# Taking the exponential twice from its PSUM bank, with two banks for the scores and three for the dense work

## The chip, the cores and the metric

The kernel runs on one core of a Trainium2 chip. The metric is the device time of one execution in microseconds (us). Engines: TensorE (PE, with PEld for its weight loads), VectorE (DVE), ScalarE (ACT), GpSimd (POOL), and SyncE (SP), which here only issues DMAs.

## What is computed

One layer of a vision transformer on 64 images in f32. The reference, cut to its lines:

```python
h = patches(x) @ W.T + b                       # 196 tokens of 768 -> 256, cls_tok ahead: 197 tokens
def attn(x):                                   # x is the layernorm of h
    q, k, v = silu(x @ Wq.T), silu(x @ Wk.T), silu(x @ Wv.T)    # 16 heads of 16
    q_dir, k_dir = q / (norm(q) + 1e-6), k / (norm(k) + 1e-6)
    scores = (q_dir @ k_dir.T) * (norm(q) * sq) * (norm(k) * sk)
    scores = where(tril, scores, -inf)
    return (softmax(scores) @ v) @ Wo.T
def ffn(x):
    y = square(relu(x @ W_fc.T)) @ W_proj.T
    mem = 0                                    # 5 steps, summed
    reset = mem > 1;  mem = 0.9 * mem + y - reset;  spike = mem > 1
    return sum(spikes) / 5
h = h + attn(layernorm(h))
out = h + ffn(layernorm(h))
```

## The kernel before

**Pairs and heads.** The 64 images are worked in 32 pairs. Dense steps (embedding, q and k, v, output projection, both ffn layers, and the transposes around the norms) work on the 2 x 197 = 394 tokens of a pair; attention works head by head: 16 heads of 2 images are 32 heads n for each pair. A head's score matrix is 197 x 197, cut into a tile of 128 x 197 and one of 69 x 69 (the mask leaves nothing else), side by side in 266 columns (PCOLS).

**One head.** `score` (L500, L502) writes the scores to a bank of family S, and `smax` (L798, L802) adds the mask in place and takes each row's maximum. When the 16 heads of an image are through, the maxima are turned, split in three bf16 parts and put as three more rows beside q. `st` (L521, L523, L525) then computes the transposed scores with the maximum subtracted and the mask added, into the bank of family T. `exp` (ScalarE, L693) reads the bank and writes the exponentials in f32 to `p32` in SBUF, and frees the bank. `p1` (ScalarE, L701) copies `p32` to f16 in `p1`. `p2` (VectorE, L813) writes the remainder `p32 - p1` in f16 to `p2`. `pv` (TensorE, L541 to L546) multiplies both f16 parts with v (kept in three bf16 parts) into a bank of family O. `o` (VectorE, L822) sums the parts for four heads at a time, and `o_div` (GpSimd, L934) divides. `p32`, `p1` and `p2` have two buffers each, used by n % 2.

**Waits around it.** `exp` of head n waits until `p2` of head n-2 has read `p32`, and for `st`. `p1` waits for `pv` of head n-2 and for `exp`. `pv` waits for `p2`. `st` waits until its bank is free.

**PSUM.** There are eight banks of 128 x 512 f32, split in families by `BANKS`: four for all dense steps (D), two for scores (S), one for the transposed scores (T), one for the outputs (O). `USES` names for each use the step that opens a bank and the step that frees it; there are 37 dense uses for each pair. `bank_uses` assigns them to the banks of a family in the order of the table below, and each step waits for its own bank.

**Order.** Each engine runs its steps in one fixed order. `STEPS_AT` gives each step of a pair a place in slots; 32 slots are a period, in which one pair enters and one leaves. `order()` sorts all places modulo 32, and the whole multiples say by how many periods a step lags: in one period the engines work on several pairs, for instance ffn of one pair beside the heads of the next and q and k of the one after that. An engine takes from this list the steps that are its own, so the places fix the order within an engine and nothing between engines; between them only semaphores count.

**Other steps that the text names.** L425 embedding, L435 and L457 transposes by TensorE, L467 q and k (`qk_mm`), L475 v, L489 `g_mm`, L554 `ot_mm` (turns the divided heads), evicted by L705 (`ot_out`), L564 `wo_mm`, L573 `ffn1_mm`, evicted by the relu L713, which GpSimd squares (L940), L584 `ffn2_mm`, read five times by the spike comparisons (L843, L846) with L851 as the last sum. L773, L784 and L789 are VectorE's steps on v, q and k, L779 the reciprocal of the norms (once for each pair), L925 (`part2_q`) the third bf16 part of q and k on GpSimd, and `rstd2` the 16 small operations of the second norm on GpSimd (L870 to L890). `restack` are the DMAs that bring the parts of q and k to the layout of the heads; head 0's score waits for all of them.

Of the kernel before, what the change touches and what calls it, by code (L numbers as in the profile page):

```python
# [65 lines left out]
def spike_thresholds():  # L66
# [31 lines left out]
    "load_x": (-52.486,),  # L98
    "embed_mm": (-33.284, -32.859, -32.132, -31.791, -29.992, -29.229),
    "embed_out": (-30.318, -28.657),  # L100
    "turn1_mm": (-28.220, -27.658),
    "turn1_out": (-27.535, -27.320),
    "stats1": (-27.496, -27.419),
    "rstd1": (-31.274,),
    "apply1": (-23.678, -23.623, -23.477, -23.186),
    "back1_mm": (-22.859, -22.818),
    "back1_out": (-21.558, -21.240),
    "qk_mm": (-21.280, -20.728, -20.024, -18.039),
    "tanh_qk": (-20.930, -20.257, -18.717, -17.424),
    "silu_qk": (-21.024, -19.292, -17.810, -17.159),  # L110
    "square": (-18.718, -18.047, -17.125, -16.153),
    "norm_mm": (-15.836,),
    "norm_out": (-14.828,),
    "over_norm": (-15.837, -15.020, -14.053, -13.964, -13.743, -13.370, -11.952, -11.867, -10.739, -10.701,
        -10.634),
    "recip": (-9.352,),
    "gate": (-6.784,),
    "g_mm": (-8.401, -7.986, -7.145, -4.021),
    "q_hat": (-8.837, -8.831, -6.105, -5.697),
    "part0_q": (-8.190, -7.849, -4.725, -3.335),  # L120
    "rest_q": (-6.021, -2.915, -2.373, 0.225),
# [2 lines left out]
    "restack": (-16.187, -12.770, -11.593, -11.363, -10.741, -9.573, -9.128, -7.829, -6.275, -5.825, -5.675,
        2.585),
    "v_mm": (-9.378, -7.331, -3.746, 0.070),
    "tanh_v": (-10.314, -5.889, -0.377, 0.974),
    "silu_v": (-7.890, -5.818, -0.485, 0.850),
    "part0_v": (-4.190, -2.902, -0.280, 7.835),
    "rest_v": (-4.463, -3.483, 6.787, 13.337),  # L130
    "part1_v": (-0.308, 16.567, 18.379, 20.803),
# [7 lines left out]
    "max_mm": (16.720, 35.399),
    "max1": (18.502, 35.367),  # L140
    "max_rest": (17.832, 34.363),
    "max2": (19.174, 36.532),
    "max3": (18.547, 31.225),
    "max_rows": (9.054, 36.010),
# [868 lines left out]
```

## Time and profile before

| | us |
|---|---|
| median of 3 runs | 2392.65 (2392.13 to 2393.26) |
| the profiled execution | 2393.18 |
| its span, first to last instruction | 2391.2 |
| mean granted clock of TensorE | 0.971 |

| engine | busy us | share of the span | instructions |
|---|---|---|---|
| TensorE | 2179.2 | 91% | 17024 |
| VectorE | 1952.8 | 82% | 7229 |
| ScalarE | 1509.0 | 63% | 4001 |
| GpSimd | 1237.0 | 52% | 2372 |

Busy is the time in which at least one instruction of the engine runs; matmuls overlap. A share over the whole span is a mean over stretches with different limits, so one period has to be looked at in pieces. A granted clock of 1.00 is 2.4 GHz and 0.5 is 1.2 GHz.

### The profile page before, as it was taken

The page shows a single profiled execution, that of the slowest core. Times are in us where ns is not written, and L with a number is a line of the kernel's source. Part 1 is how long each engine was busy: PE and PEld are TensorE (multiplying, and loading weights), DVE is VectorE, ACT ScalarE, POOL GpSimd, SP SyncE. Part 2 cuts the span into 40 slices and gives each one's busy share as a digit, 9 for nine tenths or more (in the row PEclk, how much of TensorE's full clock was granted, in tenths as well). Part 3 has the DMA queues.
Part 4 walks back from the last instruction along what each step waited for, and adds up shares of the span by engine and source line. Part 5 has one row for each costly group of instructions (what it writes and reads, how often), then busy time and mean ns, then how long its engine had stood idle before and what let it go on. Part 6 is the DMA issues. An engine that isn't in the chain of part 4 may idle for free.

```text
span 2391.2 us, 53159 instructions
## 1 busy us (share of the span) xinstructions
PE 2179.2 (91%) x17024; PEld 1421.4 (59%) x17024; DVE 1952.8 (82%) x7229; ACT 1509.0 (63%) x4001; POOL 1237.0 (52%) x2372
## 2 busy tenths in 40 slices
PE   4789999999999999999999999999999999999886
PEld 2456666666666666666666666666666666666554
DVE  3577888888888888888888888888888888888863
ACT  2467666666766666776666676666667666667552
POOL 2345455555555555545555655555564555565431
PEclk7679999999999999999999999999999999999988
DMA  3211222111122211122211112221121222111100
GB/s 116 72 52 48 65 69 69 49 53 60 49 69 70 66 50 46 56 62 70 70 55 47 59 49 70 70 69 49 51 61 49 70 70 59 47 55 49 49 9 14
DMA packets 73475, 138.08 MB, mean 58 GB/s; under 512 B 14064, under 2 KB 64240, under 8 KB 68848
## 3 DMA queue, kind: packets, MB, share of 16 engines
q1 hardware_dynamic: 73200, 134.69, 18.5%
q8 instruction: 138, 2.26, 0.4%
q14 instruction: 137, 1.12, 0.2%
HBM read 43.07 MB, written 12.91 MB: 23 GB/s over the span
## 4 chain that ended last, share of the span: by engine, by line
PE 59%; DVE 29%; issue 7%; ACT 4%; POOL 1%; ACTq 0%; DVEq 0%; POOLq 0%
PE bankD L573 15%; PE bankD L467 8%; PE bankD L425 6%; DVE p L813 6%; DVE cn L846 4%; PE bankD L584 3%; DVE bankS L802 3%; DVE th L789 3%; PE bankD L475 3%; PE bankS L502 3%; PE bankT L525 3%; PE bankT L523 2%; PE bankD L457 2%; PE bankD L564 2%; DVE cn L851 2%
## 5 line engine op out<-in xcount | busy, mean ns | idle before, releaser
L813 DVE TENSOR_TENSOR p<-p 128x266 f16<-128x266 f32 x1024 | 553.6, 546 | 146.8 <-ACT p L701 141.1
L693 ACT ACTIVATE p<-bankT 128x266 f32<-128x266 f32 x1024 | 397.4, 388 | 402.8 <-PE bankT L525 313.5
L701 ACT ACTIVATE p<-p 128x266 f16<-128x266 f32 x1024 | 423.6, 420 | 52.2 <-PE bankO L546 39.5
L802 DVE CUSTOM_DVE_ANT_0 bankS<-bankS,rowmask 128x197 f32<-128x197 f32 x1024 | 408.0, 398 | 0.0
L573 PE MATMUL bankD<-l2T,wfc 128*128 128x394 f32 x1024 | 394.6, 509 | 0.6 <-issue 0.6
L584 PE MATMUL bankD<-hs,wproj 128*128 128x394 f32 x1024 | 393.7, 508 | 0.0
L940 POOL TENSOR_TENSOR hs<-rr 128x394 f32<-128x394 f32 x256 | 220.0, 864 | 268.4 <-ACT rr L713 268.4
L425 PE MATMUL bankD<-x_sb,wtok 128*128 128x392 f32 x768 | 292.8, 506 | 8.3 <-DMA btok<-b_tok 8.3
L798 DVE CUSTOM_DVE_ANT_0 bankS<-bankS,rowmask 69x69 f32<-69x69 f32 x1024 | 232.5, 227 | 71.9 <-PE bankS L502 68.5
L525 PE MATMUL bankT<-keymask,eyeb 128*128 128x197 bf16 x1024 | 258.6, 253 | 0.0
L523 PE MATMUL bankT<-qst,kst 99*128 99x197 bf16 x1024 | 257.3, 251 | 0.0
L521 PE MATMUL bankT<-qst,kst 99*128 99x69 bf16 x1024 | 204.1, 199 | 52.0 <-ACT p L693 47.9
L925 POOL TENSOR_TENSOR part<-th,part 128x394 bf16<-128x394 f32 x128 | 120.3, 941 | 245.1 <-ACT part L675 245.1
L502 PE MATMUL bankS<-kst,qst 96*128 96x197 bf16 x1024 | 239.1, 253 | 0.0
L541 PE MATMUL bankO<-vst,p 128*128 128x51 bf16 x1024 | 192.8, 189 | 45.4 <-DVE p L813 43.3
L500 PE MATMUL bankS<-kst,qst 96*128 96x69 bf16 x1024 | 193.5, 200 | 41.3 <-DVE mx L802 37.4
L573 PEld LDWEIGHTS bankD<-l2T,wfc 128*128 128x128 f32 x1024 | 179.6, 193 | 85.3 <-issue 3.6
L584 PEld LDWEIGHTS bankD<-hs,wproj 128*128 128x128 f32 x1024 | 175.4, 190 | 82.2 <-issue 7.5
L467 PE MATMUL bankD<-lnT,wqk 128*128 128x394 f32 x512 | 200.7, 516 | 0.8 <-issue 0.8
L545 PE MATMUL bankO<-vst,p 69*128 69x51 bf16 x1024 | 190.7, 187 | 0.0
L546 PE MATMUL bankO<-vst,p 69*128 69x51 bf16 x1024 | 189.0, 186 | 0.0
L544 PE MATMUL bankO<-vst,p 128*128 128x51 bf16 x1024 | 188.9, 185 | 0.0
(109 smaller groups left out, 5725.4 us busy)
## 6 DMA issues: line engine op xcount, KB each, us to landing
qst<-part SPq DMA_DIRECT2D x192, 197.0 KB, 3.2
kst<-part SPq DMA_DIRECT2D x192, 197.0 KB, 3.0
x_sb<-x_t SPq DMA_DIRECT2D x32, 1176.0 KB, 5.4
out_t<-cn SPq DMA_DIRECT2D x32, 394.0 KB, 3.0
qst<-mp SPq DMA_DIRECT2D x192, 6.2 KB, 1.9
wfc<-w_fc SPq DMA_DIRECT2D x1, 1024.0 KB, 7.7
wproj<-w_proj SPq DMA_DIRECT2D x1, 1024.0 KB, 9.7
wtok<-w_tok SPq DMA_DIRECT2D x1, 768.0 KB, 4.1
```

The costliest lines, as they stand in the source:

```text
L425: mm = pe.matmul(psum_of("embed", m, p)[:, 0:2 * PATCHES], wtok[:, k, m * P:(m + 1) * P], x_sb[:, k, :], start=(k == 0), stop=(k == KC - 1))
L467: mm = pe.matmul(psum_of("qk", c, p)[:, 0:T2], wqk[:, k, c * P:(c + 1) * P], lnT[:, k, :], start=(k == 0), stop=(k == DC - 1))
L502: pe.matmul(s[:, TAIL:PCOLS], qst[b][0:KROWS, at, q0 + TAIL:q0 + TOK], kst[b][0:KROWS, k0:k0 + TOK], start=True, stop=True).then_inc(full_ ...
L523: pe.matmul(t[:, TAIL:PCOLS], kst[b][:, k0:k0 + P], qst[b][:, at, q0:q0 + TOK], start=False, stop=False, skip_group_check=True)
L525: pe.matmul(t[:, 0:TOK], eyeb[:, :], keymask[:, :], start=False, stop=True, skip_group_check=True).then_inc(full_of("st", n, p), 1)
L573: mm = pe.matmul(psum_of("ffn1", f, p)[:, 0:T2], wfc[:, k, f * P:(f + 1) * P], l2T[:, k, :], start=(k == 0), stop=(k == DC - 1))
L584: mm = pe.matmul(psum_of("ffn2", m, p)[:, 0:T2], wproj[:, f, m * P:(m + 1) * P], hs[:, f, :], start=(f == 0), stop=(f == FC - 1))
L693: act.activation(p32[:, n % 2, :], psum_of("st", n, p)[:, 0:PCOLS], ACT.Exp).then_inc(free_of("st", n, p), 1)
L701: act.activation(p1[:, n % 2, 0:PCOLS], p32[:, n % 2, :], ACT.Copy).then_inc(s_p1, 1)
L798: dve.tensor_tensor_reduce(out=head, in0=head, in1=rowmask[0:TAIL, 0:TAIL], scale=1.0, scalar=2 * NEG, op0=ALU.add, op1=ALU.max, accum_out ...
L802: dve.tensor_tensor_reduce(out=tail, in0=tail, in1=rowmask[:, TAIL:PCOLS], scale=1.0, scalar=2 * NEG, op0=ALU.add, op1=ALU.max, accum_out= ...
L813: dve.tensor_tensor(p2[:, n % 2, 0:PCOLS], p32[:, n % 2, :], p1[:, n % 2, 0:PCOLS], ALU.subtract).then_inc(s_p2, 1)
```

## The change

The buffer `p32` is gone. ScalarE takes the exponential of a head twice from the T bank: the step `exp` (now `exp_half`) writes it in f16 to `p1`, the step `p1` (now `exp_full`) writes it in f32 back to the same bank. VectorE's `p2` subtracts `p1` from the bank and frees it. `exp_half` waits for `pv` of head n-2 and for `st`; `exp_full` waits for nothing of its own; `pv` waits for the bank to be freed by `p2`. Family T gets two banks, and the dense family D three in place of four. `STEPS_AT` is new in all its places. The diff, with eleven of the table's entries (the others change in the same way):

```diff
@@ STEPS_AT @@
...
-    "part2_q": (-4.476, -1.920, -1.705, -0.868),
-    "score": (3.907, 4.615, 6.086, 6.433, 7.196, 7.775, 8.671, 8.861, 9.695, 10.169, 11.121, 11.248, 13.938,
-        14.127, 14.448, 16.255, 16.892, 17.507, 17.661, 18.510, 21.010, 21.576, 21.758, 23.010, 25.925,
-        27.731, 29.819, 31.055, 31.997, 32.415, 33.219, 34.412),
-    "st": (21.294, 22.751, 23.408, 25.707, 29.138, 29.301, 30.904, 32.059, 32.193, 33.587, 33.750, 35.298,
-        35.691, 36.680, 37.321, 38.219, 38.516, 39.714, 40.732, 41.181, 42.571, 42.775, 43.524, 45.843,
-        46.260, 46.820, 47.693, 48.277, 48.684, 49.876, 51.037, 52.250),
-    "exp": (21.255, 22.352, 23.568, 26.455, 28.397, 28.945, 31.680, 32.348, 33.124, 33.598, 33.993, 35.352,
-        36.821, 37.628, 37.942, 37.998, 40.097, 40.313, 41.867, 42.586, 42.944, 43.374, 45.274, 46.572,
-        47.108, 48.278, 48.393, 49.595, 49.899, 52.093, 52.187, 52.815),
-    "p1": (21.903, 22.475, 26.581, 27.387, 30.248, 30.997, 32.188, 33.289, 33.540, 33.953, 34.818, 35.689,
-        37.584, 37.760, 38.705, 38.986, 40.247, 41.823, 42.075, 42.887, 43.629, 44.458, 46.092, 47.732,
-        48.139, 49.388, 49.531, 49.745, 50.937, 52.119, 52.212, 53.597),
-    "p2": (23.528, 23.817, 26.846, 27.707, 29.314, 31.961, 32.252, 32.731, 32.921, 33.506, 33.679, 36.199,
-        36.982, 38.072, 39.681, 39.960, 40.328, 41.247, 41.575, 42.162, 43.548, 45.036, 46.385, 46.910,
-        47.382, 48.330, 48.826, 49.740, 50.095, 50.818, 52.842, 54.576),
-    "pv": (24.932, 25.083, 29.231, 29.438, 31.400, 32.077, 33.340, 33.729, 34.104, 35.080, 35.824, 36.695,
-        38.024, 38.248, 38.548, 39.333, 40.863, 41.525, 42.690, 43.609, 45.660, 46.106, 46.334, 47.196,
-        48.374, 48.620, 48.652, 50.085, 50.599, 51.299, 51.442, 54.155),
-    "ot_mm": (47.668, 57.516),
-    "ot_out": (54.922, 56.450),
-    "turn2_mm": (62.181, 62.294),
-    "rstd2": (62.871,),
...
...
+    "part2_q": (-3.764, -2.159, 4.501, 5.216),
+    "score": (4.170, 6.140, 7.059, 7.377, 7.515, 7.872, 8.277, 10.644, 10.758, 11.421, 13.018, 13.074, 14.426,
+        14.819, 15.169, 15.395, 16.947, 17.408, 17.730, 17.867, 20.388, 22.918, 23.199, 24.110, 25.317,
+        26.094, 27.562, 30.363, 32.699, 32.710, 32.753, 32.959),
+    "st": (21.410, 22.983, 23.734, 24.568, 26.485, 27.140, 29.181, 30.809, 31.892, 32.331, 33.406, 34.213,
+        34.674, 35.228, 37.530, 37.745, 39.247, 39.293, 40.670, 42.728, 43.606, 44.734, 45.448, 45.957,
+        47.219, 47.875, 48.892, 49.069, 49.500, 49.756, 51.852, 52.785),
+    "exp": (21.600, 23.728, 24.734, 25.762, 27.785, 28.197, 30.473, 31.757, 32.535, 32.748, 34.748, 35.146,
+        36.241, 37.071, 38.370, 38.734, 39.436, 39.540, 42.866, 43.289, 43.926, 44.882, 45.910, 46.785,
+        47.399, 48.383, 48.849, 49.372, 50.271, 51.386, 52.069, 53.386),
+    "p1": (23.400, 23.754, 25.093, 26.135, 27.950, 30.447, 31.253, 31.783, 32.768, 32.853, 34.906, 35.186,
+        37.418, 37.486, 38.642, 38.804, 39.595, 40.117, 42.910, 43.510, 44.595, 45.534, 46.256, 46.916,
+        47.744, 48.776, 48.929, 50.253, 51.560, 51.957, 52.112, 53.555),
+    "p2": (22.021, 23.917, 26.137, 28.018, 29.273, 30.742, 30.872, 31.363, 32.521, 33.639, 35.070, 35.652,
+        37.153, 38.236, 38.730, 39.207, 40.314, 42.045, 43.607, 43.729, 44.418, 45.801, 46.814, 47.173,
+        48.212, 48.920, 49.308, 50.466, 50.721, 51.398, 52.064, 52.923),
+    "pv": (23.007, 25.838, 26.517, 26.779, 28.020, 30.732, 31.933, 32.162, 32.754, 33.518, 34.488, 34.850,
+        37.354, 37.489, 39.245, 39.357, 42.405, 42.554, 43.604, 44.620, 45.301, 46.806, 47.138, 47.503,
+        48.711, 49.130, 49.613, 49.851, 51.784, 52.736, 53.376, 53.581),
+    "ot_mm": (53.549, 56.688),
+    "ot_out": (55.222, 56.595),
+    "turn2_mm": (59.643, 59.955),
+    "rstd2": (65.373,),
...
@@ -190,7 +189,7 @@
 H_BUFS = 3
 
 
-BANKS = {"D": 4, "S": 2, "T": 1, "O": 1}
+BANKS = {"D": 3, "S": 2, "T": 2, "O": 1}
 USES = {"embed": ("D", [("embed_mm", 0, "embed_out", 0), ("embed_mm", 3, "embed_out", 1)]),
         "turn1": ("D", [("turn1_mm", m, "turn1_out", m) for m in range(2)]),
         "back1": ("D", [("back1_mm", m, "back1_out", m) for m in range(2)]),
@@ -206,7 +205,7 @@
         "ffn2": ("D", [("ffn2_mm", 4 * m, "spikes", 6 * m + STEPS - 1) for m in range(2)]),
         "s": ("S", [("score", n, "smax", n) for n in range(SLOTS)]),
         "max": ("S", [("max_mm", i, "max_rest", i) for i in range(2)]),
-        "st": ("T", [("st", n, "exp", n) for n in range(SLOTS)]),
+        "st": ("T", [("st", n, "p2", n) for n in range(SLOTS)]),
         "o": ("O", [("pv", 4 * g, "o", g) for g in range(8)])}
 
 
@@ -287,7 +286,6 @@
         mx = sb("mx", [P, 2, 2, HEADS])
         mr = sb("mr", [HEADS, TOK])
         mp = sb("mp", [HEADS, 3, TOK], BF16)
-        p32 = sb("p32", [P, 2, PCOLS])
         p1 = sb("p1", [P, 2, PWIDE], F16)
         p2 = sb("p2", [P, 2, PWIDE], F16)
         o17 = sb("o17", [P, 2, 2, 4, OW])
@@ -323,7 +321,7 @@
         s_tv, s_v1, s_rv, s_v2, s_v3 = sem("tanh_v"), sem("v_part1"), sem("v_rest"), sem("v_part2"), sem("v_part3")
         s_stack = sem("stack_in")
         s_m1, s_m2, s_m3, s_mrow = sem("max_part1"), sem("max_part2"), sem("max_part3"), sem("max_rows_in")
-        s_p1, s_p2, s_pv = sem("p_part1"), sem("p_part2"), sem("pv_done")
+        s_p1, s_pv = sem("exponentials"), sem("pv_done")
         s_rd, s_ot = sem("denominators_inverted"), sem("heads_divided")
         s_hs = sem("ffn_hidden")
         s_cn, s_ow, s_out = sem("count_steps"), sem("out_ready"), sem("out_stored")
@@ -531,7 +529,7 @@
                 if n == 0:
                     pe.wait_ge(s_v2, 4 * (p + 1))
                     pe.wait_ge(s_v3, 4 * (p + 1))
-                pe.wait_ge(s_p2, SLOTS * p + n + 1)
+                wait_freed(pe, "st", n, p)
                 if hh == 0:
                     wait_free(pe, "o", g, p)
                 o0 = psum_of("o", g, p)[:, hh * VW:(hh + 1) * VW]
@@ -685,20 +683,16 @@
                 wait_freed(act, "max", img, p)
                 act.activation(mp[:, 1, :], mr[:, :], ACT.Copy).then_inc(s_m2, 1)
 
-            def exp(p, b, n):
-
-                if SLOTS * p + n > 1:
-                    act.wait_ge(s_p2, SLOTS * p + n - 1)
-                wait_full(act, "st", n, p)
-                act.activation(p32[:, n % 2, :], psum_of("st", n, p)[:, 0:PCOLS],
-                               ACT.Exp).then_inc(free_of("st", n, p), 1)
-
-            def part1(p, b, n):
+            def exp_half(p, b, n):
 
                 if SLOTS * p + n > 1:
                     act.wait_ge(s_pv, SLOTS * p + n - 1)
-                wait_freed(act, "st", n, p)
-                act.activation(p1[:, n % 2, 0:PCOLS], p32[:, n % 2, :], ACT.Copy).then_inc(s_p1, 1)
+                wait_full(act, "st", n, p)
+                act.activation(p1[:, n % 2, 0:PCOLS], psum_of("st", n, p)[:, 0:PCOLS], ACT.Exp)
+
+            def exp_full(p, b, n):
+                act.activation(psum_of("st", n, p)[:, 0:PCOLS], psum_of("st", n, p)[:, 0:PCOLS],
+                               ACT.Exp).then_inc(s_p1, 1)
 
             def ot_out(p, b, img):
                 wait_full(act, "ot", img, p)
@@ -718,7 +712,7 @@
                 "back1_out": lambda p, b, k: back_out(p, k, "back1", lnT),
                 "tanh_qk": tanh_qk, "square": square, "norm_out": norm_out, "tanh_v": tanh_v, "part0_v": part0_v,
                 "part1_v": part1_v, "part0_q": part0_q, "part1_q": part1_q, "max1": max1, "max2": max2,
-                "exp": exp, "p1": part1, "ot_out": ot_out, "turn2_out": lambda p, b, k: turn_out(p, k, "turn2"),
+                "exp": exp_half, "p1": exp_full, "ot_out": ot_out, "turn2_out": lambda p, b, k: turn_out(p, k, "turn2"),
                 "apply2": lambda p, b, t: apply(p, t, nw2, s_ln2, s_nt2),
                 "back2_out": lambda p, b, k: back_out(p, k, "back2", l2T),
                 "relu": relu})
@@ -810,8 +804,8 @@
 
             def part2(p, b, n):
                 dve.wait_ge(s_p1, SLOTS * p + n + 1)
-                dve.tensor_tensor(p2[:, n % 2, 0:PCOLS], p32[:, n % 2, :], p1[:, n % 2, 0:PCOLS],
-                                  ALU.subtract).then_inc(s_p2, 1)
+                dve.tensor_tensor(p2[:, n % 2, 0:PCOLS], psum_of("st", n, p)[:, 0:PCOLS], p1[:, n % 2, 0:PCOLS],
+                                  ALU.subtract).then_inc(free_of("st", n, p), 1)
 
             def heads_out(p, b, g):
```

## Rows read from the trace of the kernel before

**Rows 1.** The page: its head, and TensorE to GpSimd's busy time.

```profile
span 2391.2 us, 53159 instructions
...
PE 2179.2 (91%) x17024; PEld 1421.4 (59%) x17024; DVE 1952.8 (82%) x7229; ACT 1509.0 (63%) x4001; POOL 1237.0 (52%) x2372
```

**Rows 2.** The page, the chain that ended last, by engine.

```profile
PE 59%; DVE 29%; issue 7%; ACT 4%; POOL 1%; ACTq 0%; DVEq 0%; POOLq 0%
```

**Rows 3.** Timeline of VectorE: start, length, line; two reciprocals in a row.

```profile
1229.91 2.60 DVE L779 RECIPROCAL th<-th 32x394 f32<-32x394 f32 x1
...
1300.40 2.60 DVE L779 RECIPROCAL th<-th 32x394 f32<-32x394 f32 x1
```

**Rows 4.** Windows of one period: start:end, length, busy per engine, granted clock, DMA share, GB/s.

```profile
1200.50:1217.00 16.50, 16.49 (x147) 11.32 (x145) 12.51 (x56) 13.70 (x38) 8.47 (x12) 1.00 0.00 1
1217.00:1233.00 16.00, 14.30 (x108) 8.87 (x106) 14.81 (x44) 7.40 (x22) 11.62 (x17) 1.00 0.22 78
1233.00:1241.00 8.00, 7.58 (x47) 4.64 (x48) 7.42 (x25) 4.72 (x13) 1.46 (x4) 1.00 0.30 77
1241.00:1251.00 10.00, 8.61 (x58) 5.31 (x56) 9.96 (x33) 5.14 (x13) 5.14 (x8) 1.00 0.37 103
1251.00:1271.00 20.00, 19.52 (x178) 13.50 (x179) 15.92 (x74) 15.91 (x43) 12.09 (x37) 1.00 0.21 63
```

**Rows 5.** Groups by form, whole run: busy us, mean ns | idle before, releasers.

```profile
L813 DVE TENSOR_TENSOR p<-p 128x266 f16<-128x266 f32 x1024 | 553.6, 546 | 146.8 <-ACT p L701 141.1
L701 ACT ACTIVATE p<-p 128x266 f16<-128x266 f32 x1024 | 423.6, 420 | 52.2 <-PE bankO L546 39.5
L802 DVE CUSTOM_DVE_ANT_0 bankS<-bankS,rowmask 128x197 f32<-128x197 f32 x1024 | 408.0, 398 | 0.0
L693 ACT ACTIVATE p<-bankT 128x266 f32<-128x266 f32 x1024 | 397.4, 388 | 402.8 <-PE bankT L525 313.5 <-DVE p L813 81.4
...
L784 DVE SCALAR_TENSOR_TENSOR th<-bankD,s 128x394 f32<-128x394 f32 x128 | 69.5, 563 | 25.9 <-PE bankD L489 25.9
...
L773 DVE SCALAR_TENSOR_TENSOR v<-tv,bankD 128x256 f32<-128x256 f32 x64 | 26.4, 412 | 1.4 <-ACT tv L647 1.4
```

**Rows 6.** Single lines of VectorE: shortest/median/longest ns, first and last start.

```profile
L813 DVE TENSOR_TENSOR p<-p x1024: 387/439/1165, 111.1 to 2340.6; 128x266 f16<-128x266 f32 x171
...
L851 DVE SCALAR_TENSOR_TENSOR cn<-cn,h x64: 562/571/1032, 241.9 to 2387.8; 128x394 f32<-128x394 f32 x64
...
L846 DVE SCALAR_TENSOR_TENSOR cn<-bankD,cn x256: 556/560/571, 239.1 to 2387.2; 128x394 f32<-128x394 f32 x128
```

**Rows 7.** VectorE's groups by form in the window 1217 to 1251.

```profile
L813 DVE TENSOR_TENSOR p<-p 128x266 f16<-128x266 f32 x12 | 7.6, 648 | 0.1
```

**Rows 8.** Timeline at 1224.5, GpSimd and VectorE.

```profile
1224.55 0.87 POOL L879 TENSOR_TENSOR th<-th 32x394 f32<-32x394 f32 x1
...
1224.57 1.16 DVE L813 TENSOR_TENSOR p<-p 128x266 f16<-128x266 f32 x1
```

**Rows 9.** TensorE's waits in 1200.5 to 1271: us, times, longest.

```profile
PE bankT L521 <- ACT p L693: 1.3, 3, 0.5
PE bankO L541 <- DVE p L813: 1.2, 2, 0.7
```

**Rows 10.** Timeline, TensorE and ScalarE: qk's second matmuls and ffn1's relus.

```profile
1205.96 1.51 PE L467 MATMUL bankD<-lnT,wqk 128*128 128x394 f32 x4
...
1206.18 0.49 ACT L713 ACTIVATE rr<-bankD 128x394 f32<-128x394 f32 x1
...
1208.28 0.49 ACT L713 ACTIVATE rr<-bankD 128x394 f32<-128x394 f32 x1
```

**Rows 11.** Timeline: the turn of the divided heads, and its eviction.

```profile
1214.71 0.54 PE L554 MATMUL bankD<-eyef,ot 128*128 128x128 f32 x4
...
1232.92 0.48 ACT L705 ACTIVATE oT<-bankD 128x394 f32<-128x394 f32 x1
```

**Rows 12.** Timeline of GpSimd: the last part2_q of the pair.

```profile
1256.39 0.94 POOL L925 TENSOR_TENSOR part<-th,part 128x394 bf16<-128x394 f32 x1
```

More of the change, by code:

```diff
@@ L97 @@
 STEPS_AT = {
[L98 to L121, printed above, removed]
@@ L122 @@
-    "part1_q": (-3.758, -1.018, -0.874, 0.399),
-    "part2_q": (-4.476, -1.920, -1.705, -0.868),
[L124 to L131, printed above, removed]
@@ L139 @@
[L139 to L144, printed above, removed]
[3 rows of a table removed]
-    "exp": (21.255, 22.352, 23.568, 26.455, 28.397, 28.945, 31.680, 32.348, 33.124, 33.598, 33.993, 35.352,
[12 rows of a table removed]
-    "o_div": (28.312, 32.965, 38.078, 46.683, 47.594, 56.865, 58.058, 58.756),
-    "ot_mm": (47.668, 57.516),
-    "ot_out": (54.922, 56.450),
-    "wo_mm": (58.348, 60.967),
-    "residual": (60.402, 60.619),
@@ L166 @@
-    "turn2_mm": (62.181, 62.294),
-    "turn2_out": (62.763, 62.897),
-    "stats2": (61.885, 62.247),
-    "rstd2": (62.871,),
-    "apply2": (66.004, 66.458, 66.484, 66.517),
-    "back2_mm": (67.523, 67.634),
-    "back2_out": (67.832, 68.016),
-    "ffn1_mm": (68.629, 68.992, 69.635, 70.425, 72.330, 72.830, 77.652, 78.582),
-    "relu": (69.287, 69.708, 73.758, 74.055, 75.219, 77.181, 77.685, 80.289),
-    "square_relu": (66.848, 67.283, 70.173, 71.175, 73.088, 73.132, 76.514, 79.291),
-    "ffn2_mm": (80.427, 81.339, 82.188, 83.136, 84.112, 85.375, 86.965, 88.024),
@@ L177 @@
-    "spikes": (85.116, 85.308, 85.433, 85.570, 86.124, 86.220, 88.460, 89.900, 89.956, 90.004, 90.505, 90.981),
-    "store": (99.672,),
+    "load_x": (-61.364,),
+    "embed_mm": (-36.141, -34.515, -33.615, -31.999, -31.643, -31.285),
+    "embed_out": (-31.056, -29.326),
+    "turn1_mm": (-29.558, -28.898),
+    "turn1_out": (-28.379, -27.823),
+    "stats1": (-26.965, -26.877),
+    "rstd1": (-24.391,),
+    "apply1": (-23.538, -23.284, -22.856, -22.551),
+    "back1_mm": (-22.498, -21.755),
@@ new lines @@
+    "back1_out": (-22.229, -22.070),
+    "qk_mm": (-20.606, -19.928, -18.699, -18.541),
+    "tanh_qk": (-20.305, -19.501, -18.169, -17.627),
+    "silu_qk": (-19.816, -19.663, -18.405, -17.392),
+    "square": (-20.064, -18.760, -17.130, -16.870),
+    "norm_mm": (-16.652,),
+    "norm_out": (-15.797,),
+    "over_norm": (-16.291, -15.198, -14.966, -14.957, -14.873, -14.236, -13.978, -11.360, -11.319, -11.224,
+        -10.945),
+    "recip": (-10.787,),
+    "gate": (-4.150,),
+    "g_mm": (-9.005, -8.217, -8.002, -6.192),
@@ new lines @@
+    "q_hat": (-8.590, -7.689, -7.434, -5.912),
+    "part0_q": (-8.092, -5.805, -2.468, -1.612),
+    "rest_q": (-6.103, -2.792, -2.434, -1.953),
+    "part1_q": (-5.779, -2.219, -0.993, 0.032),
+    "part2_q": (-3.764, -2.159, 4.501, 5.216),
+    "restack": (-15.501, -13.578, -10.220, -9.824, -5.988, -5.623, -5.216, -2.057, 0.329, 0.526, 1.185, 6.568),
+    "v_mm": (-9.148, -7.270, -5.306, -1.574),
+    "tanh_v": (-8.406, -6.155, -4.088, 0.681),
+    "silu_v": (-8.737, -5.610, -1.744, 0.425),
@@ new lines @@
+    "part0_v": (-7.435, -4.262, -0.735, 4.639),
+    "rest_v": (-0.575, 9.731, 11.737, 12.933),
+    "part1_v": (-1.210, 11.581, 13.834, 17.996),
+    "part2_v": (11.077, 11.273, 15.139, 22.602),
+    "score": (4.170, 6.140, 7.059, 7.377, 7.515, 7.872, 8.277, 10.644, 10.758, 11.421, 13.018, 13.074, 14.426,
+        14.819, 15.169, 15.395, 16.947, 17.408, 17.730, 17.867, 20.388, 22.918, 23.199, 24.110, 25.317,
+        26.094, 27.562, 30.363, 32.699, 32.710, 32.753, 32.959),
+    "smax": (6.507, 6.764, 7.366, 7.984, 8.927, 9.534, 11.039, 11.298, 12.101, 12.223, 12.603, 12.718, 14.408,
+        15.535, 16.198, 16.461, 17.113, 18.024, 18.629, 19.384, 20.489, 23.312, 23.733, 25.627, 27.108,
+        29.445, 30.077, 31.900, 32.630, 33.482, 34.622, 34.814),
@@ new lines @@
+    "max_mm": (17.333, 34.393),
+    "max1": (17.698, 35.447),
+    "max_rest": (18.380, 36.001),
+    "max2": (18.940, 35.856),
+    "max3": (20.111, 38.199),
+    "max_rows": (11.924, 42.515),
[3 rows of a table added]
+    "exp": (21.600, 23.728, 24.734, 25.762, 27.785, 28.197, 30.473, 31.757, 32.535, 32.748, 34.748, 35.146,
[12 rows of a table added]
+    "o_div": (29.723, 39.550, 43.630, 45.151, 46.285, 56.690, 59.210, 60.032),
+    "ot_mm": (53.549, 56.688),
+    "ot_out": (55.222, 56.595),
+    "wo_mm": (58.089, 58.347),
+    "residual": (60.523, 61.025),
@@ new lines @@
+    "turn2_mm": (59.643, 59.955),
+    "turn2_out": (61.713, 62.199),
+    "stats2": (61.724, 61.990),
+    "rstd2": (65.373,),
+    "apply2": (66.166, 66.268, 66.537, 66.664),
+    "back2_mm": (66.262, 66.313),
+    "back2_out": (67.204, 67.594),
+    "ffn1_mm": (67.379, 67.863, 70.873, 71.589, 71.843, 72.689, 77.005, 78.811),
+    "relu": (69.563, 71.058, 72.918, 73.242, 73.732, 75.278, 78.221, 79.976),
+    "square_relu": (71.990, 72.088, 72.674, 73.639, 74.835, 75.262, 77.736, 79.344),
+    "ffn2_mm": (80.705, 81.718, 82.876, 82.893, 84.422, 84.910, 86.895, 87.611),
@@ L179 @@
+    "spikes": (83.631, 83.938, 84.435, 84.712, 85.101, 87.673, 89.572, 89.768, 90.119, 90.308, 90.524, 92.252),
+    "store": (107.645,),
 }
```

4 lines of the change are left out of this document (removed), and 2 rows, old and new, of the table STEPS_AT.

## The prediction, made before the result was known

> **What bounds the kernel now.** I read the page's first part, then the chain that ended last, then one period of the steady part on all engines, and then looked for the instructions of the changed lines in it. The profiled span is 2391.2 us and the profiled run took 2393.2 us, 0.5 us above the median of the runs shown (2392.65). [rows 1] TensorE is busy for 91% of it and VectorE for 82%, and neither is simply the bound: the chain is TensorE for 59% and VectorE for 29%. [rows 1, 2] The work repeats once for each pair of images. The reciprocal of the norms, one for each pair, starts at 1229.91 and again at 1300.40, so a period is 70.5 us, and there are 32. [rows 3] Cut into stretches, one period has two kinds of time. From 1251 to 1217 of the next period (36.5 us) TensorE is busy 19.52 of 20 and 16.49 of 16.5 us, and VectorE has slack: TensorE sets the pace. From 1217 to 1251 (34 us) it is VectorE's: it is busy 14.81 of 16, 7.42 of 8 and 9.96 of 10 us, and TensorE idles 1.70 + 0.42 + 1.39 = 3.5 us there, of 4.0 us in the whole period. [rows 4] ScalarE is busy 46.9 of 70.5 us and has room nearly everywhere. TensorE's clock is at its upper level, 2.4 GHz (1.00), through the period. [rows 4]
>
> **VectorE's difference (L813).** It takes 546 ns on average, but its median is 439 and it goes from 387 to 1165: it is not a slow operation, it is one that is sometimes held up. [rows 5, 6] In the stretch 1217 to 1251 its 12 executions average 648 ns, [rows 7] while L846 never takes over 571 ns anywhere, though most of its executions fall in the same stretch of each period. [rows 6] L813 has both inputs in SBUF, L846 has one in PSUM. At 1224.55 GpSimd starts a tensor op of 0.87 us, and the L813 that starts beside it at 1224.57 takes 1.16 us. [rows 8] So with the exponential read from the ST bank I expect the long ones to disappear. The new duration comes from rows with a PSUM input: 563 ns for 394 columns (L784) and 412 for 256 (L773) give 1.09 ns a column, and 412 + 10 x 1.09 = 423 ns for 266. [rows 5] The ends are 387 (the shortest now) and 546 (nothing gained); I take 423, which two rows of the same kind enclose. Over 1024 executions this is 126 us less of VectorE, 3.9 us a period. Only what lies in VectorE's stretch is on the path: 12 x (648 - 423) = 2.7 us a period. The rest lies beside TensorE's work and is hidden. What is late next is TensorE, which has 3.5 us of idle to give in that stretch, so it does not cap the 2.7, but the waits won't all line up: I take 2.2.
>
> The Trainium skill speaks partly against this (VectorE: DVE Perf Modes, section "The TRN2 errata"): a VectorE instruction with its source in PSUM has a fixed part of 120 cycles, against 58 with its source in SBUF, that is 65 ns more. By that rule, an estimate, L813 would go from 387 to 452 ns, and the gain on the path would be 12 x (648 - 452) = 2.35 in place of 2.7 us, some 10 us less over the run. The trace doesn't bear the rule out: L851, with both inputs in SBUF, is 562 ns at its shortest, and L846, with one in PSUM, is 556, for the same 394 columns. [rows 6]
>
> **ScalarE's pair (L693, L701).** The first exponential now writes f16 into p1 (388 ns for the same read and as many columns), so it costs what it cost. [rows 5] The second replaces a copy of 420 ns that read SBUF; it reads and writes PSUM. No row shows ScalarE writing PSUM. From below the nearest is L693 (388), which reads PSUM; from above, L802 shows that VectorE's in-place work on a bank takes 398 ns for 197 columns where the PSUM rows above would give 412 - 59 x 1.09 = 348, 50 ns more, hence 438. [rows 5] I take 388, 32 ns less than now, 1 us a period of ScalarE, and nothing of it on the path. The second exponential waits for nothing that its neighbour has not waited for; it needed L693's semaphore before. Its cover is ScalarE's 23.6 us of slack a period.
>
> **Waits that go and come.** exp waited for the difference of two heads before (81.4 us of ScalarE's idle in the run); that wait goes with p32. [rows 5] It now waits for the pv of two heads before, which the copy waited for until now (39.5 us). [rows 5] The wait moves ahead by one instruction: queued behind it on ScalarE are both exponentials of the head and whatever evictions follow (relu above all, for which ffn1's banks wait). In the new table exp stands 0.9 slots behind that pv on average where it stood 0.5 behind, so I put the cost at 0 to 1.2 us a period (39.5 / 32) and take 0.1. The ST bank: TensorE idles 1.3 us a period for L693 to free the one bank, [rows 9] and the next st can be written only when exp is done. With two banks, each held until the difference, that wait should go. At most 1.3 us, but two of the three waits fall in VectorE's stretch, where the time is already counted; I take 0.4. The 1.2 us that pv waits for L813 [rows 9] is part of the 2.2 above.
>
> **The dense pool from four banks to three.** What hides it: four are rarely needed at once. One place where they are: when qk's second matmuls start at 1205.96, two of ffn1's banks still wait for their relus of 1206.18 and 1208.28 and qk's first bank is open as well. [rows 10] With three banks that qk would wait until the first relu has read, at 1206.67: 0.7 us, in a stretch where TensorE sets the pace. From the tables in the diff, I laid each use from its first matmul to its last reader over the 32 slots: in the new one four or more overlap over 8.0% of the slots, 5.6 us of 70.5. That is the upper end of the cost; the lower is below nothing, as the new order shortens the holds. The largest: ot's bank is opened at 1214.71 and read by the eviction at 1232.92, 18 us; [rows 11] its table places are 7.3 slots apart before and 1.7 after, 12 us less of one bank. The mean of banks open falls from 2.04 to 1.96. I take +0.4 us. The rest of the new order moves nearly every step by a slot or so; the steps keep their engines, sizes and DMAs. One move is larger: the last two part2_q on GpSimd go from slots -1.7 and -0.9 to 4.5 and 5.2, both behind the 16 small operations of rstd2, where only the last was (it starts at 1256.39), [rows 12] and the restack of them on SyncE's queue and then score 0 wait for it. That puts one more operation of 0.94 us between turn2, on which rstd2 rests, and score 0; TensorE's own order puts 8.2 slots between these two in place of 5.7, 5.5 us more. I cost it at nothing; without that cover it is 0.9 us a period.
>
> **The sum.** -2.2 - 0.4 + 0.1 + 0.4 = -2.1 us a period, to 68.4. I count 31 of 32 periods, since the first runs at the lower clock: -65 us. 2393 - 65 = 2328 us.
>
> **Rivals.**
> 1. *TensorE is late next at once.* It is 94% busy in the period, and the 4.0 us of idle are pieces of under 1 us [rows 4, 9]; if the faster difference only turns into waits for the next matmul, a third of it stays: -0.7 us, 2371 us. For: the chain is TensorE for 59%. Against: in VectorE's stretch TensorE idles 3.5 us. 0.15.
> 2. *No change*: L813 is as long as before because p1 is still in SBUF and the long ones came from something else, or gains and bank waits cancel. 2393 us. Against it is L846. 0.08.
> 3. *Slower, by the dense banks.* TensorE stops for the fourth bank in its own stretch. The place is ffn1 and qk behind relus that are late, as at 1205.96. It decides from 2.1 + 0.4 = 2.5 of the 5.6 us on (45% of the overlap). At three quarters, 4.2 us, it gives -2.1 - 0.4 + 4.2 = +1.7 us, 2446 us; at all of it +3.1 us, 2489 us. For: the pool is shared by 37 uses a period and the order is strict. Against: the shorter holds. 0.17.
> 4. *More than forecast.* The whole idle of TensorE, 4.0 us a period, goes: -128 us, 2265 us. 0.10, as the faster difference also lets VectorE free banks sooner.
>
> **How the numbers follow.** Forecast 2328 us with 0.50. Rivals 1 and 4 are faster too: 0.75 faster. Within 0.2% (which is about what a measurement of this kernel can tell from no change) 0.08, slower 0.17. The range has to leave out no more than 0.2: from 2265, all of TensorE's idle gone, to 2405, which takes in rivals 1 and 2 and the first part of 3. Cases above 2405 hold 0.14, below 2265 some 0.04.
>
> **What would show it.** L813 with mean and median near 423 ns and no execution over 600; if its mean stays over 500, the step on SBUF inputs is wrong. ScalarE's two lines at 388 each; the second over 440 would break the bound. No waits of TensorE's st for ScalarE. The reciprocals 68.4 us apart. TensorE's idle in the dense lines (L467, L573, L425), which is now near nothing, tells whether three banks are enough: over 2.5 us a period it makes rival 3. If VectorE is no longer full over any 10 us and the period hasn't moved, it is rival 1.

## The result and the profile after

| | before | after |
|---|---|---|
| median, us | 2392.39 (2391.36 to 2393.26, 4 runs) | 2286.62 (2285.05 to 2291.28, 4 runs) |
| ratio | | 0.9561, 95% interval 0.9545 to 0.9578 |
| profiled span, us | 2391.2 | 2283.1 |

The change saves 106 us, 4.4%. I forecast 65 us (2328 us, range 2265 to 2405): the direction and the range held, the size was short by 41 us. The page after, head, busy times and chain, beside [rows 1, 2]:

```profile
span 2283.1 us, 52137 instructions
...
PE 2133.2 (93%) x17024; PEld 1397.4 (61%) x17024; DVE 1787.6 (78%) x7228; ACT 1468.9 (64%) x4001; POOL 1109.3 (49%) x2372
...
PE 69%; DVE 16%; ACT 5%; DMA 4%; issue 3%; POOL 2%; SPq 0%; ACTq 0%; DVEq 0%
```

VectorE is busy 165 us less, and its part of the chain falls from 29% to 16%. GpSimd does the same instructions in 128 us less: it was held up beside VectorE as well. TensorE's busy time fell by 46 us with the same 17024 matmuls, so busy wasn't all work; this matters below. DMA is new in the chain, with 4%.

The changed lines, by form, beside [rows 5] (line 691 writes p1 in f16, 694 is the second exponential, 807 the difference), and then the difference alone with its shortest, median and longest, beside [rows 6]:

```profile
L691 ACT ACTIVATE p<-bankT 128x266 f16<-128x266 f32 x1024 | 398.9, 390 | 462.2 <-PE bankT L523 342.9
L807 DVE TENSOR_TENSOR p<-bankT,p 128x266 f16<-128x266 f32 x1024 | 429.9, 428 | 143.5 <-ACT bankT L694 135.2
...
L694 ACT ACTIVATE bankT<-bankT 128x266 f32<-128x266 f32 x1024 | 384.1, 384 | 0.0
```

```profile
L807 DVE TENSOR_TENSOR p<-bankT,p x1024: 359/429/439, 105.6 to 2232.2; 128x266 f16<-128x266 f32 x171
```

The difference takes 428 ns on average and never over 439; before it was 546 and up to 1165. The period, by two reciprocals in a row, is 67.3 us where it was 70.5 [rows 3] (31 x 3.16 us are 98 us), and its windows answer to [rows 4]:

```profile
1247.66 2.59 DVE L773 RECIPROCAL th<-th 32x394 f32<-32x394 f32 x1
...
1314.99 2.59 DVE L773 RECIPROCAL th<-th 32x394 f32<-32x394 f32 x1
```

```profile
1201.00:1243.00 42.00, 40.14 (x351) 26.74 (x349) 30.44 (x149) 31.92 (x89) 24.71 (x53) 1.00 0.23 70
1243.00:1257.50 14.50, 13.42 (x103) 8.39 (x101) 13.96 (x41) 5.99 (x17) 4.88 (x9) 1.00 0.01 3
1257.50:1268.00 10.50, 10.33 (x66) 6.65 (x67) 10.20 (x38) 7.32 (x19) 3.94 (x8) 1.00 0.28 71
```

VectorE's stretch shrank from 34 to 25 us; in the other 42 us it is busy only 30.4.

### The profile page after: what moved, and what is told of

It reads as the page before. It is cut to its first block, busy times and chain, and to the rows that moved or that the text cites. A ratio compares the mean times of both kernels' runs of the same rounds, so it can differ in the third digit from the quotient of the medians.

```text
span 2283.1 us, 52137 instructions
## 1 busy us (share of the span) xinstructions
PE 2133.2 (93%) x17024; PEld 1397.4 (61%) x17024; DVE 1787.6 (78%) x7228; ACT 1468.9 (64%) x4001; POOL 1109.3 (49%) x2372
## 3 DMA queue, kind: packets, MB, share of 16 engines
q14 instruction: 129, 1.06, 0.2%
## 4 chain that ended last, share of the span: by engine, by line
PE 69%; DVE 16%; ACT 5%; DMA 4%; issue 3%; POOL 2%; SPq 0%; ACTq 0%; DVEq 0%
PE bankD L571 14%; PE bankD L582 10%; PE bankD L423 9%; PE bankD L465 8%; PE bankD L562 4%; DMA kst<-part 4%; DVE th L773 4%; DVE cn L840 3%; PE bankT L523 3%; PE bankD L473 3%; PE bankT L521 3%; PE bankS L500 3%; DVE p L807 2%; ACT bankT L694 2%; PE bankD L433 2%
## 5 line engine op out<-in xcount | busy, mean ns | idle before, releaser
L691 ACT ACTIVATE p<-bankT 128x266 f16<-128x266 f32 x1024 | 398.9, 390 | 462.2 <-PE bankT L523 342.9
L807 DVE TENSOR_TENSOR p<-bankT,p 128x266 f16<-128x266 f32 x1024 | 429.9, 428 | 143.5 <-ACT bankT L694 135.2
L694 ACT ACTIVATE bankT<-bankT 128x266 f32<-128x266 f32 x1024 | 384.1, 384 | 0.0
L582 PE MATMUL bankD<-hs,wproj 128*128 128x394 f32 x1024 | 381.4, 500 | 0.0
L571 PE MATMUL bankD<-l2T,wfc 128*128 128x394 f32 x1024 | 379.2, 503 | 0.8 <-issue 0.8
L934 POOL TENSOR_TENSOR hs<-rr 128x394 f32<-128x394 f32 x256 | 214.8, 844 | 250.8 <-ACT rr L707 250.0
L582 PEld LDWEIGHTS bankD<-hs,wproj 128*128 128x128 f32 x1024 | 180.1, 190 | 85.0
L498 PE MATMUL bankS<-kst,qst 96*128 96x69 bf16 x1024 | 195.5, 199 | 27.8 <-DMA kst<-part 14.4
```

Source lines behind the costliest of these rows:

```text
L571: mm = pe.matmul(psum_of("ffn1", f, p)[:, 0:T2], wfc[:, k, f * P:(f + 1) * P], l2T[:, k, :], start=(k == 0), stop=(k == DC - 1))
L582: mm = pe.matmul(psum_of("ffn2", m, p)[:, 0:T2], wproj[:, f, m * P:(m + 1) * P], hs[:, f, :], start=(f == 0), stop=(f == FC - 1))
L691: act.activation(p1[:, n % 2, 0:PCOLS], psum_of("st", n, p)[:, 0:PCOLS], ACT.Exp)
L694: act.activation(psum_of("st", n, p)[:, 0:PCOLS], psum_of("st", n, p)[:, 0:PCOLS], ACT.Exp).then_inc(s_p1, 1)
L807: dve.tensor_tensor(p2[:, n % 2, 0:PCOLS], psum_of("st", n, p)[:, 0:PCOLS], p1[:, n % 2, 0:PCOLS], ALU.subtract).then_inc(free_of("st", n, ...
```

## The experiments

Every kernel has its own runs of the kernel before on the same chip (2392 to 2394 us). The four runs of one kernel spread over 13 us in the widest cases (the first kernel below, and the one with a wait between the exponentials), so a difference of a few us between two kernels of this list is not told from none.

**The SBUF input, undone in the changed kernel.** Theory A is that the input from PSUM is the gain, theory B the order.

```diff
-                act.activation(psum_of("st", n, p)[:, 0:PCOLS], psum_of("st", n, p)[:, 0:PCOLS],
+                act.activation(p32[:, n % 2, :], psum_of("st", n, p)[:, 0:PCOLS],
...
-                dve.tensor_tensor(p2[:, n % 2, 0:PCOLS], psum_of("st", n, p)[:, 0:PCOLS], p1[:, n % 2, 0:PCOLS],
+                dve.tensor_tensor(p2[:, n % 2, 0:PCOLS], p32[:, n % 2, :], p1[:, n % 2, 0:PCOLS],
```

> The changed kernel with one thing undone: the second exponential is written to an SBUF tile p32 (two buffers) and VectorE subtracts from it there, so its difference has two SBUF inputs again; order, banks and semaphores are those of the changed kernel, and the ST bank is still held until the difference. Theory A (the gain is that the difference has one SBUF input and is no longer held up beside GpSimd): the difference's mean goes from 428 back to over 500 ns, its longest over 1000, and the time is between 2340 and 2392 us, that is at least half of the 106 us is lost. Theory B (the gain is the new order and the second ST bank): the difference gets slower in the same way, but the time stays within 15 us of 2287.

2343.1 us (ratio 0.979, 0.9764 to 0.9817): 56 of the 106 us are lost, so theory A at its lower end. The difference in this kernel, by form, and alone with its shortest, median and longest:

```profile
L808 DVE TENSOR_TENSOR p<-p 128x266 f16<-128x266 f32 x1024 | 537.6, 533 | 146.2 <-ACT p L695 133.4
```

```profile
L808 DVE TENSOR_TENSOR p<-p x1024: 359/435/1214, 106.2 to 2282.5; 128x266 f16<-128x266 f32 x171
```

Its shortest is the 359 ns of the changed kernel and its median 435 against 429. The place of the input costs next to nothing by itself; only the long executions come and go. Laid against GpSimd's instructions in the trace, 318 of the 1024 executions overlap none of them: these average 430 ns and none takes over 442. All 262 executions over 600 ns overlap one. In the kernel before it is the same: 308 overlap none (433 ns on average, 441 at most), and all 221 over 600 ns overlap one. In the changed kernel 678 overlap one and average 426 ns. So the long executions need both, two SBUF inputs and GpSimd at work beside them.

**One input in the kernel before.** The other side of the same question: old order, old banks, every wait kept. The subtraction is left out.

```diff
-                dve.tensor_tensor(p2[:, n % 2, 0:PCOLS], p32[:, n % 2, :], p1[:, n % 2, 0:PCOLS],
-                                  ALU.subtract).then_inc(s_p2, 1)
+                dve.tensor_reduce(p2[:, n % 2, 0:PCOLS], p32[:, n % 2, :].unsqueeze(2),
+                                  AX.X, ALU.max).then_inc(s_p2, 1)
```

> The kernel before, order and banks unchanged, with the difference replaced by a VectorE reduction over an axis of length one that reads p32 alone and writes p2: the subtraction is left out, the number of columns and every wait stay. It has one SBUF input. Theory A: no execution over 600 ns, mean near 430, and the time falls by at least the 65 us of my sum, 2287 to 2328 us. Theory B: mean near 430 as well, but at most 25 us faster, since the old order sets the pace.

2340.7 us (0.9781, 0.9765 to 0.9798), 52 us faster. That lies between the two expectations, 13 us short of A's. The cause is as A has it:

```profile
L813 DVE TENSOR_REDUCE p<-p x1024: 381/423/434, 110.8 to 2289.4; 128x266 f16<-128x266 f32 x171
```

This input is in SBUF too, but it is the only one, and nothing takes over 434 ns. GpSimd's busy time falls here too, from 1237.0 to 1133.6 us. So it is two SBUF inputs, not SBUF, that hold the instruction up. (This run also changes the operation, from a subtraction to a reduction; the changed kernel, with the same subtraction and one SBUF input, has no long execution either.) By the means, the old order takes 126 us from VectorE's difference (546 to 423 ns) and 52 us show in the time, 41%; the new order takes 108 us (533 to 428 ns) and 56 us show, 52%.

**Order and banks under the old code.**

> The kernel before with the new order and the new split of the banks (three dense, two ST), but its own code: exponential to p32, copy to p1, difference of two SBUF tiles, the ST bank freed by the exponential. Theory A: as slow as the kernel before or nearly, 2350 to 2400 us. Theory B: under 2320 us.

2370.9 us (0.9908, 0.9893 to 0.9923): 22 us faster, within what A expects. The order and the banks together gain 22 us without the new code.

**The banks alone.**

```diff
-BANKS = {"D": 4, "S": 2, "T": 1, "O": 1}
+BANKS = {"D": 3, "S": 2, "T": 2, "O": 1}
```

> The kernel before with only the banks split anew (three dense, two ST); order and code unchanged, the ST bank is freed by the exponential. My sum gave -0.4 us a period for the second ST bank and, with the old table, up to +2.5 us (four or more dense uses overlap over 3.6% of its slots) for the lost dense bank, half of which I expect: 2393 to 2440 us, near 2405. If dense banks don't matter, 2380.

2539.7 us (1.0616, 1.06 to 1.0632): 147 us slower, far over my upper end of 2440. TensorE's waits in this kernel, pv's for the difference and then those for the dense banks (us in the run, times, longest):

```profile
PE bankO L541 <- DVE p L813: 59.6, 97, 1.5
PE bankD L573 <- ACT rr L713: 29.7, 29, 1.3
PE bankD L467 <- DVE s L767: 26.0, 29, 0.9
PE bankD L489 <- DVE th L784: 23.4, 29, 0.8
...
PE bankD L475 <- DVE th L784: 20.1, 32, 0.7
...
PE bankD L573 <- DVE s L767: 14.9, 29, 0.5
PE bankD L457 <- ACT lnT L623: 13.8, 29, 0.5
PE bankD L425 <- ACT nt L612: 13.5, 29, 1.0
...
PE bankD L554 <- DVE th L784: 9.6, 29, 0.3
...
PE bankD L435 <- ACT l2T L623: 6.2, 27, 0.2
```

They are nine small waits for dense banks in nearly every period, 157 us in all, and none of them is in the list of the kernel before. That this is near the 147 us lost is no balance: TensorE's idle time in the run grew by only 108 us (from 212 to 320), since other waits shrank beside the nine, and its busy time grew by 43 us with the same matmuls. The changed kernel, with three banks and the new order, has one such wait, wo's matmul that waits until q_hat has read its bank:

```profile
PE bankD L562 <- DVE th L778: 20.0, 29, 0.7
```

The second ST bank, by contrast, did what I expected of it: TensorE's wait for the exponential (48 us over the run before, 1.3 us in the period shown) [rows 9] is 0.5 us here. (In the changed kernel, which holds the bank until the difference, TensorE waits 8.6 us in the run for that.)

**One long hold shortened.** The kernel above with ot_mm moved.

```diff
-    "ot_mm": (47.668, 57.516),
+    "ot_mm": (53.549, 57.516),
```

> e3 (old order and code, three dense and two ST banks, 2540 us) with one number changed: the first turn of the divided heads, ot_mm, moves from slot 47.7 to 53.5, where the new order has it, so its dense bank is held for 1.4 slots in place of 7.3. If that long hold is what the lost bank collides with, some 12 us of one bank a period come free and most of the 147 us of e3 come back: 2400 to 2460 us. If the collisions are those of ffn1 and qk behind late relus, which this doesn't touch, it stays over 2500 us.

2520.8 us (1.0537, 1.0521 to 1.0552). It brings back 19 of 147 us and stays over 2500 us, as expected if the collisions lie elsewhere; the first expectation missed by far. Even the 19 us don't look like the dense bank's. The waits for dense banks are what they were to within 0.4 us each; what fell is pv's wait for the difference, from 59.6 us in the kernel above:

```profile
PE bankO L541 <- DVE p L813: 42.0, 106, 1.5
```

So the long hold of ot, whose shortening I had named as what covers the lost bank, shows no part in it. Moving ot_mm also changes which heads' matmuls stand before and behind it on TensorE, and pv's wait moved with that. The collisions are the nine places above.

**The copy turned into an exponential.** The kernel with new order, new banks and old code (2370.9 us), with the copy replaced.

```diff
                 act.activation(p32[:, n % 2, :], psum_of("st", n, p)[:, 0:PCOLS],
-                               ACT.Exp).then_inc(free_of("st", n, p), 1)
+                               ACT.Exp)
...
-                wait_freed(act, "st", n, p)
-                act.activation(p1[:, n % 2, 0:PCOLS], p32[:, n % 2, :], ACT.Copy).then_inc(s_p1, 1)
+                act.activation(p1[:, n % 2, 0:PCOLS], psum_of("st", n, p)[:, 0:PCOLS], ACT.Exp).then_inc(s_p1, 1)
```

> e6 (new order and banks, old code, 2371 us) with one step changed: the copy of p32 to p1 becomes a second exponential read from the ST bank, so it no longer waits for the first one and no longer reads SBUF; the bank is now held until the difference. The exponential to p32 still comes first and still waits for the difference of two heads before, not for pv. e2 (2343 us) differs from this only in which of the two comes first and in where that wait stands. Theory C (28 us between e6 and e2 come from the copy's wait for the exponential just ahead of it): 2335 to 2350 us. Theory D (they come from the place of the waits, or from the free SBUF buffer p32): 2365 to 2375 us.

2345.3 us (0.9795, 0.9779 to 0.9812): 26 us faster, and 2 us from the first kernel of this list, in which the pv wait stands ahead of both; both kernels' runs spread wider than that. TensorE's waits around the heads, first with the copy, then with the second exponential:

```profile
PE bankO L540 <- DVE p L812: 61.1, 106, 2.6
```

```profile
PE bankT L520 <- DVE p L810: 30.2, 37, 1.0
...
PE bankO L540 <- DVE p L810: 23.2, 40, 2.7
```

pv's wait for the difference falls by 38 us. In exchange st now waits 30 us in the run for its bank, which is held until the difference. So where the pv wait stands is worth little, and replacing the copy is worth 26 us, net of the longer hold. I had priced it at nothing.

**A wait between the exponentials.** The changed kernel, with a semaphore that the second exponential waits for and the first sets.

```diff
+                act.wait_ge(s_half, SLOTS * p + n + 1)
                 act.activation(psum_of("st", n, p)[:, 0:PCOLS], psum_of("st", n, p)[:, 0:PCOLS],
```

> The changed kernel with a semaphore between the two exponentials of a head: the second waits until the first has ended, as the copy did before the change. Nothing else differs. Theory C: 15 to 30 us slower than the changed kernel, 2302 to 2317 us. Theory D, and my prediction, which priced this wait at nothing: within 5 us of 2287.

2302.4 us (0.9631, 0.9611 to 0.9651): 16 us slower. ScalarE's timeline, first of the changed kernel, then with the wait (start, length, line, idle before):

```profile
1244.29 0.39 ACT L691 ACTIVATE p<-bankT 128x266 f16<-128x266 f32 x1 [2.26 <-PE bankT L523]
1244.58 0.39 ACT L694 ACTIVATE bankT<-bankT 128x266 f32<-128x266 f32 x1
```

```profile
1243.22 0.39 ACT L691 ACTIVATE p<-bankT 128x266 f16<-128x266 f32 x1 [2.26 <-PE bankT L523]
1243.65 0.38 ACT L695 ACTIVATE bankT<-bankT 128x266 f32<-128x266 f32 x1
```

Without the wait the second starts 0.29 us after the first, while that still runs; with it, 0.43 us. The 0.14 us are paid once for each head whose exponentials stand side by side, on the way from st to pv. In both traces these are 460 of the 1024 heads (starts under 0.5 us apart), so 64 us of delay, of which 16 show in the time. ScalarE sat idle for 2.26 us just before: it has slack, and the pair is on the path all the same, as ScalarE idles there because it waits for st.

**The load of x.** The chain of the changed kernel in one period (start, us, what):

```profile
1205.98 0.33 SPq L382
...
1206.36 7.39 DMA kst<-part
...
1213.80 0.21 PE bankS L498
```

L382 is the load of x (1176 KB). In the old table it stands at slot 11.5, in the new one at 2.6, ahead of the last restack, which is then issued behind it and takes 7.4 us where the median of its kind is 3.1. It does so in every period from the third on: 5.6 to 7.5 us, with most near 6. Head 0's score waits for it, its weight load in nearly every period and its matmul in ten:

```profile
PE bankS L498 <- DMA kst<-part: 14.4, 10, 5.0
```

```profile
PEld bankS L498 <- DMA kst<-part: 30.7, 30, 5.2
```

```diff
-    "load_x": (-61.364,),
+    "load_x": (-56.000,),
```

> The changed kernel with the DMA that loads x moved from slot 2.6 to slot 8.0 of SyncE's order, behind the last restack of k (slot 6.6). In the trace of the changed kernel the last restack is issued right behind the load of 1176 KB and takes 7.4 us to land, and head 0's score waits for it; DMA is 4% of the chain, 2.8 us a period. Theory E (this wait is on the path): the restack lands in about 3 us, and the time falls by 25 to 80 us, 2207 to 2262 us. Theory F (another wait takes its place at once, as TensorE has other work there): under 10 us.

2271.2 us (0.9492, 0.9478 to 0.9506): 15 us faster than the changed kernel, the fastest kernel of this study. Both expectations missed (25 to 80, under 10): the wait was on the path, but the 4% that the chain gave it were 91 us. The list of waits was the better guide: 14.4 us of TensorE's idle in the changed kernel, 3.7 us (one wait) in this one. Moving the load back to slot 13.1, behind the rows of the maxima too, gives nothing more, 2271.2 us (0.949, 0.9475 to 0.9506):

> The changed kernel with the load of x moved further back than in e4 (2271 us), to slot 13.1, behind the rows of the maxima and the store as well. In e4's trace the rows of the maxima are issued 4.5 us behind the load, and TensorE's st waits 8 us in the run for them. If the load slows them, this gives another 0 to 10 us, 2260 to 2271 us; if x then comes late for the embedding at slot 27.9, or nothing else hangs on it, 2271 us or more.

**Restack still earlier.** The 2271 us kernel with GpSimd's last part2_q ahead of rstd2.

```diff
-    "part2_q": (-3.764, -2.159, 4.501, 5.216),
+    "part2_q": (-3.764, -2.159, 0.300, 1.100),
...
-        ... 1.185, 6.568),
+        ... 1.185, 2.000),
```

> The kernel of the run before with GpSimd's last two part2_q moved from slots 4.5 and 5.2 to 0.3 and 1.1, ahead of rstd2 and its 16 small operations (slot 1.4), and the last restack from 6.6 to 2.0. If score 0 still waits for the parts of k and not only for the DMA behind the load, this gives up to 2 us a period more, 60 us; if rstd2 is what ffn1 waits for, its 1.9 us of delay costs as much. I expect between 20 us faster and 10 us slower than the run before.

2400.7 us (1.0032, 1.0019 to 1.0045): 129 us slower than without it, where I expected at most 10. Its chain in one period:

```profile
1253.76 0.53 ACT part L673
1254.35 0.94 POOL part L919
1255.37 0.23 POOL nw L877
...
1259.62 0.20 POOL nw L884
...
1260.35 1.57 ACT nt L616 x3
```

```profile
PE bankD L455 <- ACT nt L616: 108.2, 33, 8.7
```

A window behind that wait in another period, TensorE at work throughout (start:end, length, busy of TensorE, its weight loads, VectorE, ScalarE and GpSimd, then the granted clock):

```profile
551.00:554.00 3.00, 3.00 (x17) 2.30 (x17) 2.83 (x11) 2.77 (x9) 0.88 (x2) 0.53 0.00 1
```

GpSimd works its steps strictly in order. The last part2_q waits for ScalarE's part until 1254.35, and the 16 small operations of rstd2 (4.4 us) now stand behind it, with apply2, back2 and ffn1 behind those. I had counted the 1.9 us of the two operations and not the wait that they bring along. TensorE's wait for apply2 grew from 18.6 to 108.2 us, 90 of the 129. The clock accounts for most of the rest. In the period of the window TensorE idled 2.9 us for apply2 until 548.8, and from 551 to 554 its granted clock averaged 0.53, mostly the lower level. Such a stretch comes back in most periods of this kernel, and in none between 210 and 2130 us of the 2271 us kernel. The mean granted clock is 0.958 against 0.976, by which (1 - 0.958) x 2398 - (1 - 0.976) x 2268, an estimate, up to 46 us are the clock's.

## Why the prediction was right in direction and short in size

The steps add up by differences of kernels that differ in one thing: order and banks 22 us (2393.0 to 2370.9), the copy turned into an exponential 26 (to 2345.3), the place of the wait 2 (to 2343.1), the input from PSUM 56 (to 2286.6): 106. The split holds for this order of steps; the 2 us are less than the runs of those two kernels spread. Set against the terms of my sum, the difference gave 56 us where I had 68, the copy 26 for nothing, order and banks 22 for nothing, and the moved wait 2 where I had charged 3: together the 41 us by which I was short.

1. *VectorE's difference.* Right in cause and duration: 423 ns forecast, 428 measured, none over 600 (the longest 439). The cause is GpSimd beside two SBUF inputs, as I had read from one execution. Taking 2.2 us a period for the path was too much: 31 x 2.2 = 68 us against 52 and 56 measured. The Trainium skill's rule on a PSUM source (VectorE: DVE Perf Modes, section "The TRN2 errata"), by which I had estimated 65 ns more, isn't seen in this operation: median 429 ns with the source in PSUM, 435 with it in SBUF.
2. *ScalarE's pair.* The durations are as forecast (390 and 384 ns; 388 each). The step that failed is the price on the path, "nothing of it on the path", "Its cover is ScalarE's 23.6 us of slack a period". It is worth 26 us. I had even named the semaphore that the copy needed and let ScalarE's slack pay for it. Slack over a period doesn't cover a latency: st, exponential, copy, difference and pv follow each other in each head. The wait put back into the changed kernel costs 16 us. The other 10 I didn't separate; candidates are the copy's 420 ns against 384 and VectorE's difference, whose mean fell from 549 to 532 ns when the copy went. The wait that moved ahead, which I took at 0.1 us a period, grew from 39.5 to 117.8 us of ScalarE's idle and cost nothing that the runs can tell.
3. *Order and banks.* I took -0.4 for the second ST bank, +0.4 for the dense bank, and nothing for the rest of the order: zero, and it was -22 us. The dense bank by itself was sized well under the new order: one wait of 20 us, 0.65 a period, where I had 0.4; so the gain is the rest of the order's and the ST bank's, which I didn't separate and whose mechanism stays open. Reading overlaps out of the table misled me both ways. (The shares were also low: counted again from the two tables, four or more dense uses overlap over 9.7% of the new slots, 6.9 us, where I had 8.0%, and over 5.3% of the old, 3.7 us, where I had 3.6%.) For the old table it gave 2.5 us a period (3.7 counted again) as the most that a lost bank could cost, and it cost 4.7 (147 / 31). For the new table it gave up to 5.6 us (6.9), and 0.65 are left. The places order each engine; they are not times. The shorter hold of ot, my argument for why it would work, changed no wait for a dense bank under the old order; what fell with the 19 of 147 us was pv's wait for the difference, by 18 us.
4. *The moved steps.* I wrote that the other moves cost nothing and named part2_q, for which the cover held: with load_x out of the way, TensorE's score waits for the restack once in the run, 3.7 us. Ahead of rstd2 both are far worse placed, as the 129 us of the last experiment show, though that run moved the restack as well. I missed the move that mattered, load_x past the last restack on SyncE's queue. It costs 15 us.
5. *Rival 4's end*, all of TensorE's 4.0 us of idle a period gone, 2265 us, was no true floor (and counts 32 periods where the sum has 31; with 31 it is 2269). In the windows after, TensorE still idles 3.1 us of 67.0. Most of what the period lost was TensorE's busy time, which fell by 46 us in the run. A likely reason is that the end of a matmul counts as busy while the next one waits, as the ffn matmuls keep nearly their mean (509 to 503 ns and 508 to 500) while the time covered by them falls by 28 us. The ends of matmuls are modelled in the profile, so this is not shown.

Rival 3 described a real danger: under the old order and code the lost dense bank cost 147 us, more than the whole change gained. The new code was not run with the old order. What decided against the rival was the order, which I could not judge from the table. Rivals 1 and 2 are out, as the period fell by more than forecast.

## What to carry to other kernels

A VectorE instruction whose mean is far over its median deserves a look at its operands and at what GpSimd does beside it: here, leaving it one SBUF input took away every long execution. When an engine has slack, ask whether its instruction lies in a chain that repeats per head or per tile: a wait between two neighbours on an idle engine cost 16 us, 0.14 us at a time over 460 heads. Banks and order are one change: the same split of PSUM cost 147 us under one order and a wait of 20 us under another, so neither can be priced alone. After any new order the DMA queue has to be read for a large load that slipped ahead of a small transfer that somebody waits for. And when a run is much slower than its longer waits explain, read its granted clock too.
